# Attention with scores made twice: row maxima from one product, transposed exponentials from another

## The diff under test

- Scores are made with queries on partitions, without the mask; VectorE reduces them to row maxima, in stages 0 and 1 with an instruction that adds the mask and takes the maximum. This runs 10 heads ahead.
- The negated maxima, four heads at a time, are split in two bf16 parts, turned by two matmuls, copied by ScalarE and loaded by a DMA into two further rows of the stacked queries; the stacked keys have ones there.
- A second product of contraction 98 makes scores with keys on partitions, shifted by the maximum and, in stages 0 and 1, with the transposed mask added. One exponential of 128x512 (128x384 in stage 0) per head writes the transposed probabilities where the values' product reads them. The probabilities' transposes and their copies are gone.
- GpSimd adds the two key halves of each head's exponentials; one matmul per head with ones sums them over partitions. VectorE takes the reciprocal of 128x256 sums twice per sequence and multiplies.
- The bias of the values goes into the output bias, once per stage. The first bf16 casts of queries and keys, and the key bias, go to ScalarE. The loops are written out; the work of a sequence is spread over slots, one per head, by `due`.

```diff
+        def slots():
+            return range(-26, H * B + 24)
+        def due(s, offset):
+            t = (s - offset) // H
+            return t if (s - offset) % H == 0 and 0 <= t < B else None
...
+            def row_max(g, i):
+                dve.wait_ge(s_sc, H * g + i + 1)
+                wait_past(dve, s_shp, 2 * HEADS * g - 2 * HEADS + 2 * (i // 4 + 1))
+                src = bank[i % 2]
+                if mask is None:
+                    nc.vector.reduce_max(row_top[:, i, :], src[:, 0:TJ * cols].rearrange("p (j k) -> p j k", j=TJ), AX.X).then_inc(s_mx, 1)
+                else:
+                    for j in range(TJ):
+                        last = nc.vector.tensor_tensor_reduce(masked[:, i % 2, j, 0:cols], src[:, j * cols:(j + 1) * cols], mask[:, j, 0:cols],
+                                                              1.0, -3.0e38, ALU.add, ALU.max, accum_out=row_top[:, i, j:j + 1])
+                    last.then_inc(s_mx, 1)
+            def shift_parts(g, r):
...
+                nc.vector.tensor_scalar(to[:, :, 0, :], top_, -1.0, None, ALU.mult).then_inc(s_shp, 1)
+                dve.wait_ge(s_shp, 2 * (HEADS * g + r) + 1)
+                nc.vector.scalar_tensor_tensor(to[:, :, 1, :], top_, -1.0, to[:, :, 0, :], ALU.mult, ALU.subtract).then_inc(s_shp, 1)
+            def normalise_heads(g, f):
...
+                nc.vector.reciprocal(inverse[:], bank[4 + f][:, S:2 * S]).then_inc(s_rc, 1)
+                dve.wait_ge(s_rc, 2 * g + f + 1)
+                wait_past(dve, s_y, g - 1)
+                nc.vector.tensor_tensor(oT[:, g % 2, f, :], inverse[:], bank[4 + f][:, 0:S], ALU.mult).then_inc(s_on, 1)
...
+            def add_halves(g, i):
+                pool.wait_ge(s_ex, H * g + i + 1)
+                wait_past(pool, s_pv, HEADS * g + i // 4 - 1)
+                nc.gpsimd.tensor_tensor(psums[:, i % 8, :], probsT[:, i % 8, 0, :], probsT[:, i % 8, 1, :], ALU.add).then_inc(s_ps, 1)
...
+            def load_shifts(g, r):
+                f, s = r // 2, r % 2
+                sp.wait_ge(s_shc, HEADS * g + r + 1)
+                sp.dma_start(qS[STACK:SHIFTED, g % 2, 8 * f + s:8 * f + 8:2, :], shift_rows[:, r % 2, :]).then_inc(s_shd, 16)
...
+            def scores(g, i):
...
+                for j in range(TJ):
+                    last = nc.tensor.matmul(bank[i % 2][:, j * cols:(j + 1) * cols], qS[0:STACK, g % 2, head_of(i), j * P:(j + 1) * P],
+                                            kS[0:STACK, g % 2, head_of(i), span(cols, j)], start=True, stop=True)
+                last.then_inc(s_sc, 1)
+            def scores_across(g, i):
+                if i % 4 == 0:
+                    pe.wait_ge(s_shd, 16 * (HEADS * g + i // 4 + 1))
+                wait_past(pe, s_ex, H * g + i - 1)
+                to = bank[2 + i % 2]
+                if maskT is not None:
+                    nc.tensor.matmul(to[:, 0:TJ * cols], identb[:], maskT[:, :, 0:cols].rearrange("p k q -> p (k q)"), start=True, stop=False,
                                      skip_group_check=True)
+                for k in range(TJ):
+                    last = nc.tensor.matmul(to[:, k * cols:(k + 1) * cols], kS[0:SHIFTED, g % 2, head_of(i), k * P:(k + 1) * P],
+                                            qS[0:SHIFTED, g % 2, head_of(i), span(cols, k)], start=maskT is None, stop=True,
+                                            skip_group_check=True)
+                last.then_inc(s_s2, 1)
...
-            def transpose_probs(b, g):
-                pe.wait_ge(s_ex, at(b, RSTEP, TJ * (g + 1), base * RSTEP))
...
-                        last = nc.tensor.transpose(bank[2 + g % 2][:, k * S + j * P:k * S + (j + 1) * P],
-                                                   probs[:, g % 4, j, k * P:(k + 1) * P], ident[:])
...
             def attend(g, r):
...
+                for c in range(4):
+                    last = nc.tensor.matmul(bank[4 + f][32 * c:32 * c + 32, S:2 * S], which[:, HD * s:HD * s + 32],
+                                            psums[:, (4 * r + c) % 8, :], start=False, stop=s == 1,
+                                            tile_position=(0, 32 * c), skip_group_check=True)
...
+            def exponentials(g, i):
+                act.wait_ge(s_s2, H * g + i + 1)
+                wait_past(act, s_pv, HEADS * g + i // 4 - 1)
+                to, frm = near(i % 8, cols), bank[2 + i % 2][:, 0:TJ * cols].rearrange("p (k q) -> p k q", k=TJ)
+                nc.scalar.activation(to, frm, ACT.Exp).then_inc(s_ex, 1)
```

More of the change, by code:

```diff
@@ L77, in decoder_kernel @@
         bk = [sb(f"bk{i}", [P, DH]) for i in range(3)]
-        bv = [sb(f"bv{i}", [P, D]) for i in range(3)]
+        bv = [sb(f"bv{i}", [P, DH]) for i in range(3)]
         bo = [sb(f"bo{i}", [P, D]) for i in range(3)]
@@ L86, in decoder_kernel @@
         va = sb("va", [P, 2, TJ, H // 2, 3 * HD])
-        neg_max = sb("neg_max", [P, H, TJ])
-        probs = sb("probs", [P, 4, TJ, S])
+        row_top = sb("row_top", [P, H, TJ])
+        masked = sb("masked", [P, 2, TJ, S], BF16)
+        shift = sb("shift", [P, 2, TJ, 2, 4], BF16)
+        shift_rows = sb("shift_rows", [8, 2, S], BF16)
+        psums = sb("psums", [P, 8, S])
+        which = sb("which", [P, 3 * HD])
         oT = sb("oT", [P, 2, DH, S])
-        sums = sb("sums", [P, 2, TJ, H])
-        rec = sb("rec", [P, TJ, H])
-        rec_b = sb("rec_b", [P, TJ, D])
+        inverse = sb("inverse", [P, S])
         NEAR = P + WINDOW
@@ L278, in decoder_kernel, with head_of @@
         STACK = HD * len(Q_TERM)
+        SHIFTED = STACK + 2
         NSTACK = 16 * (len(Q_TERM) + len(K_TERM))
         NPART = 4
[L281 to L293, removed]
+        AHEAD = 10
+        HEADS = 4
+        def head_of(i):
+            return 8 * (i // 8) + 2 * (i % 4) + i // 4 % 2
         def wait_past(engine, sem_, value):
@@ L345, in values @@
[L345 to L357, removed]
@@ L369, in add_residual @@
                                         bank[6][:].rearrange("p (j d) -> p j d", j=TJ), ALU.add).then_inc(s_res, 1)
                 residual_stats(dve, b, n)
[L372 to L410, removed]
-            base = B * L
[L414 to L427, removed]
-                nc.gpsimd.tensor_tensor(q_part[:, 2], qT[:], q_part[:, 1], ALU.subtract).then_inc(s_qpart, 1)
-            front(0)
-            with pool.Fori(1, B) as b:
-                front(b)
@@ new lines, in attention_dve @@
+            for s in slots():
+                ahead = s + AHEAD
+                if 0 <= ahead < H * B:
+                    row_max(base + ahead // H, ahead % H)
+                for r in range(HEADS):
+                    if (t := due(s, 4 * r - 7)) is not None:
+                        shift_parts(base + t, r)
+                if (t := due(s, -25)) is not None:
+                    normalise_tokens(t)
+                if (t := due(s, -17)) is not None:
+                    key_rest(base + t, 0)
+                if (t := due(s, -16)) is not None:
+                    key_rest(base + t, 1)
+                for f in range(DH):
+                    if (t := due(s, 12 + 8 * f)) is not None:
+                        normalise_heads(base + t, f)
+                if (t := due(s, 22)) is not None:
+                    add_residual(base + t, t)
@@ new lines, in attention_pool, with add_bias, query_rest @@
+        def attention_pool(pool, L, n):
+            base = B * L
+            def add_bias(b):
+                pool.wait_ge(s_xn, NT * n + TJ * (b + 1))
+                nc.gpsimd.tensor_tensor(X[:, b * TJ:(b + 1) * TJ, :], X[:, b * TJ:(b + 1) * TJ, :],
+                                        bo[L][:].unsqueeze(1).broadcast_to([P, TJ, D]), ALU.add).then_inc(s_xb, 1)
+            def query_rest(g, p):
+                pool.wait_ge(s_qpart, NPART * g + 2 * p + 1)
+                if p == 0:
+                    nc.gpsimd.tensor_tensor(qT[:], qT[:], q_part[:, 0], ALU.subtract).then_inc(s_qpart, 1)
+                else:
+                    nc.gpsimd.tensor_tensor(q_part[:, 2], qT[:], q_part[:, 1], ALU.subtract).then_inc(s_qpart, 1)
+            def add_halves(g, i):
+                pool.wait_ge(s_ex, H * g + i + 1)
+                wait_past(pool, s_pv, HEADS * g + i // 4 - 1)
+                nc.gpsimd.tensor_tensor(psums[:, i % 8, :], probsT[:, i % 8, 0, :], probsT[:, i % 8, 1, :], ALU.add).then_inc(s_ps, 1)
+            pool.wait_ge(s_bo, L + 1)
+            for s in slots():
+                if 0 <= s < H * B:
+                    add_halves(base + s // H, s % H)
+                if (t := due(s, -24)) is not None:
+                    add_bias(t)
+                if (t := due(s, -18)) is not None:
+                    query_rest(base + t, 0)
+                if (t := due(s, -16)) is not None:
+                    query_rest(base + t, 1)
@@ L455, in attention_sync, with load_context, stack @@
-            if cross:
-                load_context(0, 0)
-            front(0, 0, True)
-            with sp.Fori(0, B // 2 - 1) as i:
```

(193 more changed lines are left out.)

256 lines of the change are left out of this document (86 added, 170 removed).

## The program it belongs to

```python
def attention(x_norm, kv_source, mask):
    q = (x_norm @ Wq + bq) / sqrt(16)
    k = kv_source @ Wk + bk
    v = kv_source @ Wv + bv
    scores = einsum("bhsd,bhtd->bhst", q, k) + mask
    attn = softmax(scores, axis=-1)
    out = einsum("bhst,bhtd->bhsd", attn, v)
    return x + merge_heads(out) @ Wo + bo
```

## The kernel as it stood

| what | value |
|---|---|
| median time of the runs | 2056.86 us |
| span of the profiled execution | 2056.9 us |
| busy: PE, VectorE (DVE), ScalarE (ACT), GpSimd (POOL) | 1680.7, 1031.9, 848.2, 281.3 us |
| chain that ended last | PE 60%, DVE 17%, ACT 8%, issue 7% |
| 450 to 500 us (stage 1): busy PE, DVE, ACT, POOL | 45.40, 36.22, 35.97, 7.45 us; granted clock 0.97 |
| 1700 to 1750 us (stage 4): busy PE, DVE, ACT, POOL | 40.84, 38.39, 31.77, 8.17 us; granted clock 0.90 |
| POOL addition of 128x256 fp32, mean (L1197, 64 times) | 873 ns |
| last residual addition of stage 0, of stage 1, of stage 4 | 296.8, 579.7, 1874.8 us |
| first row maximum of stage 0, of stage 1, of stage 4 | 55.9, about 329, 1622.8 us |

### One profiled run, no edit

How to read it: one execution, slowest core, us unless ns; L and a number is a source line. 1 busy time by engine, 2 the same in 40 slices (tenths; PEclk the granted TensorE clock), 3 DMA queues, 4 the chain that set the end, 5 groups by cost and what they waited for, 6 DMA issues and landing times.

```text
span 2056.9 us, 32229 instructions
## 1 busy us (share of the span) xinstructions
PE 1680.7 (82%) x10266; PEld 1334.2 (65%) x10297; DVE 1031.9 (50%) x2600; ACT 848.2 (41%) x2805; POOL 281.3 (14%) x278
## 2 busy tenths in 40 slices
PE   1888886888862999937999999999996588877799
PEld 1666664666651666626888788888885465656688
DVE  3677755777761000154544354354442477775444
ACT  1566674676740122102333233233331376675322
POOL 2212202212105011100101011011000212211000
PEclk9899998999965999977999999999998799997799
DMA  7345375355502133340000000000000545340000
GB/s 154 44 55 61 41 195 72 47 62 62 117 8 86 59 123 122 109 130 1 1 1 1 2 1 1 2 1 1 1 1 24 88 53 72 41 56 1 6 15 20
DMA packets 97118, 99.63 MB, mean 48 GB/s; under 512 B 16102, under 2 KB 90531, under 8 KB 96752
## 3 DMA queue, kind: packets, MB, share of 16 engines
q1 hardware_dynamic: 91072, 89.92, 23.8%
q0 software_dynamic: 3072, 7.45, 1.0%
q10 hardware_dynamic: 2864, 0.86, 0.2%
HBM read 42.50 MB, written 18.91 MB: 30 GB/s over the span
## 4 chain that ended last, share of the span: by engine, by line
PE 60%; DVE 17%; ACT 8%; issue 7%; DMA 3%; POOL 2%; SPq 1%; ACTq 1%; DVEq 1%; POOLq 0%
PE bank L918 5%; PE bank L930 5%; PE bank L529 4%; PE bank L491 4%; ACT probs L653 3%; PE bank L1327 3%; PE bank L1535 3%; PE bank L1545 3%; PE bank L1295 3%; DVE neg_max L383 3%; PE bank L545 3%; PE bank L1232 3%; PE bank L1270 2%; PE bank L565 2%; PE bank L518 2%
## 5 line engine op out<-in xcount | busy, mean ns | idle before, releaser
L653 ACT ACTIVATE probs<-bank,neg_max 128x256 f32<-128x256 f32 (+1 forms) x768 | 346.3, 465 | 271.4 <-DVE neg_max L383 267.2
L383 DVE TENSOR_REDUCE neg_max<-bank 128x2 f32<-128x512 f32 (+1 forms) x384 | 241.9, 639 | 190.7 <-PE bank L518 190.4
L529 PE MATMUL bank<-ident,probs 128*128 128x128 f32 x1536 | 248.3, 286 | 93.2 <-ACT probs L653 58.0
L529 PEld LDWEIGHTS bank<-ident,probs 128*128 128x128 f32 x1536 | 180.4, 146 | 129.7 <-ACT probs L653 61.2
L518 PE MATMUL bank<-arena 96*128 96x256 bf16 (+1 forms) x768 | 147.0, 274 | 23.9 <-DMA arena<-q_part 21.6
L653 ACT ACTIVATION_READ_ACCUMULATOR probs<-bank,neg_max 128x1 f32 x768 | 162.1, 211 | 0.0
L1197 POOL TENSOR_TENSOR arena<-arena,ones 128x256 f32<-128x256 f32 x64 | 55.9, 873 | 595.7 <-ACT arena L1418 595.7
L375 DVE COPY arena<-bank 128x512 f32<-128x512 f32 x192 | 130.9, 682 | 6.1 <-PE bank L529 5.6
L1232 PE MATMUL bank<-ctxs,arena 128*128 128x256 f32 (+1 forms) x512 | 121.5, 361 | 2.4 <-DVE arena L1114 1.9
L545 PE MATMUL bank<-arena,va 128*32 128x256 f32 x1536 | 115.5, 423 | 2.3 <-ACT arena L641 2.3
L518 PEld LDWEIGHTS bank<-arena 96*128 96x128 bf16 x768 | 75.2, 101 | 63.5 <-ACT probs L653 11.5
(11 more groups left out here) (289 smaller groups left out, 3335.7 us busy)
## 6 DMA issues: line engine op xcount, KB each, us to landing
arena<-k_part SPq DMA_DIRECT2D x144, 128.0 KB, 4.2
arena<-q_part SPq DMA_DIRECT2D x144, 128.0 KB, 6.3
arena<-in_L_ffn_w SPq DMA_DIRECT2D x16, 1024.0 KB, 7.8
xe_rows<-arena SPq DMA_DIRECT2D x16, 257.0 KB, 10.2
arena<-xe_rows SPq DMA_DIRECT2D x16, 257.0 KB, 8.6
out_rows<-arena SPq DMA_DIRECT2D x4, 1024.0 KB, 14.3
ctxs<-in_ctx SPq DMA_DIRECT2D x16, 256.0 KB, 6.7
arena<-out_rows SPq DMA_DIRECT2D x16, 256.0 KB, 5.9
```

The source lines that it names most:

```text
L383: nc.vector.reduce_max(neg_max[:, i, :], bank[SCORES[i]][:, 0:TJ * cols].rearrange("p (j k) -> p j k", j=TJ), AX.X, negate=True).then_inc( ...
L529: last = nc.tensor.transpose(bank[2 + g % 2][:, k * S + j * P:k * S + (j + 1) * P], probs[:, g % 4, j, k * P:(k + 1) * P], ident[:])
L653: nc.scalar.activation(probs[:, i % 4, j, span(cols, j)], bank[SCORES[i]][:, j * cols:(j + 1) * cols], ACT.Exp, bias=neg_max[:, i, j:j + 1 ...
```

## Forecast, written ahead of the run

TensorE was taken to bound the three attention stages; periods falling from 30 to about 26, 25 and 24 us save 120 us over 8 sequences, less 15 to 25 us for fills: 1955 us, 8 in 10 between 1880 and 2040.

## On the chip

The kernel now needs 2.3% more time.

The changed kernel takes 2104.49 us (median, 2099.46 to 2106.55), against 2057.1 us (2052.59 to 2059.9) for the kernel before: a ratio of 1.0232, 95% interval 1.021 to 1.0254. It is slower by about 47 us. The profiled execution has a span of 2102.0 us.

A forecast was written before the change was run, and what follows sets the result against it.

The forecast's parts named there:

- TensorE bounds the stages, and the change takes work from it.: Three attention stages: TensorE limits; 0.1 to 0.2 us less per head, leaving 24, 23 and 21.5 us per sequence.
- The 1.91 us per head: Attention stage before the change: time of one head, 240.7 us for 126 heads, so 30.5 us a sequence.
- Working 10 heads ahead should fill nearly all of its waits.: Attention stages: TensorE's idling on the chain from scores to copy nearly vanishes; period falls from 30 to about 26, 25, 24 us.
- VectorE at 21 to 23.5 us.: Attention stages: VectorE's estimated work per sequence, after dropping copies and key casts and gaining reciprocals, 21 to 23.5 us.
- The two prices: VectorE: masked maximum as two instructions of about 0.41 us each; reciprocal of 256 columns about 1.9 us each.
- The rival named in the prediction: Stages 0 and 1: masked maximum at twice its estimate, 37 us per sequence, about 2150 us; slower had chance 0.15.
- GpSimd's additions: Attention stages: 0.87 us each, 14 us per sequence, 18 with GpSimd's other work; might stretch VectorE.
- "15 to 25 us for longer fills.": Given back from the gain: first shifts need maxima, a turn and a DMA before any exponential; 15 to 25 us.
- The eight periods: Attention stages: shorter time per sequence saves 15 us over the three stages, times 8 sequences, 120 us.

## Afterwards

### Why the prediction was wrong

The prediction was 1955 us, faster with a chance of 0.81; measured were 2104.49 us, a ratio of 1.0232. The main cause is a queue: the third of the four DMAs that load a sequence's shift rows stands in SyncE's queue behind 12 DMAs that stack the next sequence's parts, 0.60 us of issue each. In the trace it was issued 8.8 us after its data was ready, and TensorE stood idle for shift rows 102.7 us in 25 stops, 98.6 us of it for this third load. With the loads issued by ScalarE and nothing else changed the kernel took 1973.68 us, and with the third load alone put back on SyncE 2104.38 us.

Point by point:

- **TensorE bounds the stages, and the change takes work from it.** This held. TensorE's busy time per sequence was forecast at 24, 23 and 21.5 us in stages 1, 4 and 0; with ScalarE issuing the shift loads it was 24.9, 21.6 and 21.3, for 26.8, 25.1 and 25.6 in the kernel before (busy time from first to last row-maxima score, over 8). The time per sequence was forecast at 26, 25 and 24 us. With ScalarE issuing the shift loads it was (513.4 - 302.3)/8 = 26.4, (1771.0 - 1575.0)/8 = 24.5 and (239.5 - 50.0)/8 = 23.7 us. In the changed kernel it was 31.5, 30.4 and 29.6, and before the change 30.5, 30.5 and 29.1. (The prediction has two small slips. The 1.91 us per head divides 240.7 us by 126 heads where the stretch has 125 steps, and 45.40 of 50 us busy are 27.7 us of the 30.5, not 27. Neither moves the forecast much.)
- **"Working 10 heads ahead should fill nearly all of its waits."** This step failed. The row maxima did run ahead, and with the queue out of the way TensorE was busy for 89 to 96% of the three stages' middles. But between a maximum and its exponential the change puts a new chain (two bf16 parts, a turn, a copy, a DMA), and that DMA goes through a queue that program order shares with 24 stacking DMAs per sequence instead of 12 before. The forecast charged the DMA to the fill of a stage alone. No term of the sum was SyncE's, whose issue time is not counted as busy in the profile's table of engines: 24 x 0.60 + 4 x 0.65 = 17 us per sequence, against 12 x 0.6 = 7 us before. That is far from full; the place in the queue did the harm. With the same 28 DMAs on SyncE, but the 12 stacking DMAs put behind the fourth load, the waits for shift rows fell to 2.9 us and the kernel took 2038.08 us; TensorE then waited 85.2 us for stacked queries, for 28.9 in the changed kernel.
- **VectorE at 21 to 23.5 us.** With ScalarE issuing the loads it was busy 21.0, 19.8 and 19.6 us per sequence in stages 1, 4 and 0. The two prices were about right: each half of the masked maximum took 0.42 us, for 0.41, and one followed another after 0.34; the reciprocal took 1.75 us, for 1.9. The rival named in the prediction, that the maximum would cost twice its estimate, gave about 2150 us. That the measured time came within 46 us of it is chance, as its condition didn't occur.
- **GpSimd's additions** were 0.74 us each, for 0.87. They waited for ScalarE (108.7 us of 200 in stage 1), and VectorE's instructions beside them kept their length.
- **"15 to 25 us for longer fills."** Mis-sized. What a stage takes from its last row-maxima score to its last residual was 8.6, 8.5 and 8.5 us before in stages 0, 1 and 4 (stage 0: 241.7 - 233.1). With ScalarE issuing the loads it was 27.8, 21.4 and 22.4 us, 46 us more in all. The eight periods give back 8 x (5.4 + 4.1 + 6.0) = 124 us, for 120 forecast; 124 - 46 = 78 us, and that kernel's profile is 81 us under that of before. So the forecast, but for the queue, would have missed by 19 us (1973.68 against 1955). The scores are made 10 heads ahead, so the work of the last heads falls in this time: in stage 1, 14.6 us passed between the last of those scores and the last shifted one. In the changed kernel this time was 21.7, 21.4 and 21.6 us, 39 of the 50.2 us that its stages lost; the periods, which should have won 120 us, lost the other 11.

Of the 126.5 us between the profiled spans of the changed kernel (2102.0) and of the one with ScalarE issuing the loads (1975.5), 95.6 are waits for shift rows. The other 31 fit the clock: the same 10409 matmuls were busy for 1681.8 and 1644.5 us, 37 us apart; from first to last row-maxima score the granted clock was 0.87, 0.89 and 0.88 in stages 0, 1 and 4 against 0.96, 0.96 and 0.97; and one stop of 3.4 us was followed by 6.5 us at 0.57. No run held the clock while keeping the stops, so that share is read from the traces, not shown by experiment.

The Trainium skill, "DMA: Bandwidth & Descriptors", section "Issuing engines are not separate DMA queues", says that DMAs issued on several engines save only the sequencer's time, "which is usually small relative to the DMA itself". For one load the trace agrees, 0.65 us of issue and 1.77 us from issue to landing. What 12 issues ahead of it cost is of another size: it waited 8.8 us to be issued, and moving the loads to another queue saved 131 us.

The Trainium skill, "DMA: Bandwidth & Descriptors", section "Rules for kernel authors", advises to coalesce many small transfers into one large one. The measurement goes both ways here. With the loads on SyncE, stacking in 12 DMAs of 128 KB took 2082.17 us, 22 us less than with 24 of 64 KB. With the loads on ScalarE it took 2097.37 us, 124 us more, as the first scores then wait for the whole sequence's parts (112.2 us of waits, for 29.2).

The Trainium skill, "TensorE: Matmul & The Clock Gate", "Part 1: The HAM clock gate", names 1.2 GHz as the clock after idleness and 2.4 GHz when busy; the granted clock of 0.57 over the 6.5 us behind a stop of 3.4 us, and of 1.00 over the next 8, agrees.

### What to carry to other kernels

When a change puts a small DMA on the path between two steps of every sequence, follow its issuing queue: what stands ahead of it in program order, at the price per issue that the timeline shows, and when it is wanted. Issue it from an engine that has no other transfers queued ahead of it; here the one that made its data did, at 0.62 us per issue. Merging or moving the DMAs ahead of it is not the same cure, since they too are waited for; look at the wait that takes the place of the one removed.

### What the runs showed of the hardware

- An issue on SyncE's queue occupied it 0.60 us for a stacking DMA and 0.65 us for a shift load; on ScalarE's 0.62 us (medians). The span of an issue hardly depended on the bytes (64 or 128 KB: 0.60 us).
- A shift load of 4 KB took 1.7 to 1.8 us from issue to landing behind transfers of 64 KB, and 3.8 to 5.1 us just behind six of 128 KB. A queue of its own didn't shield it: issued by ScalarE it let TensorE go on after 3.9 to 4.5 us while SyncE's transfers of 128 KB were under way, and it took 4.7 to 5.7 us beside transfers of 257 KB to 1 MB.
- The instruction that adds a mask and takes the maximum (128x256 fp32 from PSUM) took 0.41 to 0.43 us, also while GpSimd worked beside it for about half of the time. The reading of its accumulator (0.08 us) overlaps its end, and the next one began 0.34 us after its start. The reciprocal of 128x256 took 1.75 us, four times an addition of that size (0.42 us).
